# Layer 0's attention: the swapped half of the queries from ScalarE instead of two DMAs, and one transfer for the scales of a weight block

## The chip, the core and the metric

The kernel runs on one core of a Trainium2 chip as a single program. Inside the core five engines work in parallel, each on its own in-order list of instructions: TensorE (PE, matrix products), VectorE (DVE), ScalarE (ACT), GpSimd (POOL) and SyncE (SP), which here does nothing but issue DMA transfers. The engines meet only at semaphores. The metric is the device time of one execution in microseconds (us), as the median of several runs.

## What is computed

The program has two layers. Both add a gated residual to their input. The change lies in layer 0, in the attention and in the preparation of the packed weights that runs beside it:

```python
# layer 0, x: [1, 2048, 256]
xn = layernorm(x)
q = (xn' @ Wq) in 16 heads of 128;  k, v = one shared head each      # xn' = a second layernorm, times gamma
q = q * cos + rotate_half(q) * sin;  k = k * cos + rotate_half(k) * sin
# rotate_half(t) = concatenate([-t[..., 64:], t[..., :64]])
s = softmax(causal(q @ k.T * 128 ** -0.5)) @ v @ Wo
W = table[4-bit code] * scales        # gate, up and down weights, one scale per 32 codes
g = silu(ffn(xn, W_gate, W_up, W_down))
x = x + s * g
# layer 1: attention with ALiBi, then 64 experts of which each token takes 8 (untouched here)
```

## The kernel before, in words

A setup phase (up to about 93 us) makes the normalized, transposed input and the rotated keys and values. Then comes `attention0_phase`, which ends near 1215 us, then `mlp0_phase`, then layer 1. The change touches `attention0_phase`, and in `layouts` the form of one input.

The attention works in **units**. A unit is one head for a pair of query tiles of 128 rows that have 17 key tiles between them (the first group of 16 units has one tile of 16 key tiles). There are 136 units in 9 groups (`GROUPS`, `UNITS`). The scores of a unit fill two pieces of 1024 columns. For each piece ScalarE takes the exponent out of PSUM (line 698), casts it to a high fp16 part (706), VectorE makes the low part (659), and SP turns the 512 KB of both parts by one DMA transpose (450) into the layout that TensorE needs as the left operand. Three units later (`LAG`) TensorE weighs the values with it (595), VectorE divides by the row sums (653), GpSimd splits the result into two fp16 parts (530, 531), SP turns these by a smaller transpose (457), and after three more units (`LATER`) TensorE projects them with Wo (607).

Each engine walks through the same steps `k` in a list written by hand; nothing reorders it at run time. On SP a step holds the transpose of an output, the two transposes of a unit, and from time to time other transfers. The buffers are few: three PSUM tiles `S` for scores, three buffers `probs`, five `rows` and six `PT`.

Every four units the next 4 heads' queries are made, seven units ahead (`LEAD`, `ASK`); this is called an **ask**, and there are 34 of them. TensorE computes them (48 matmuls, line 557) into one of the three `S` tiles. ScalarE copies them to `qraw` (720). The rotation needs the two halves of 64 partitions exchanged as well: SP waits for the copy and moves the halves by two DMAs into `qswap` (436). GpSimd multiplies `qraw` with cos and `qswap` with sin (500), adds them and splits the sum (505 to 508), spread over the steps two to four after the ask. The cos and sin tables of a group come by six DMAs (`load_rope`) in the ninth step of the group before.

Beside that the packed weights of the feed-forward part are decoded, in 16 blocks, one every eight units (`load_block`, `FIELDS`). SP loads 192 KB of codes into `raw` and the scales into `scl`: these by eight DMAs, each of which spreads one row of HBM over 16 partitions. VectorE cuts the fields out of `raw` in step `8b + 1` (668 to 670), and GpSimd multiplies them with the scales (516 to 521). `raw` and `scl` are single buffers: a load waits until GpSimd has counted `unpacked` up to the end of the block before.

Of the kernel before, what the change touches and what calls it, by code (L numbers as in the profile page):

```python
# [18 lines left out]
P = 128  # L19
# [4 lines left out]
CH = 512  # L24
# [11 lines left out]
NBLK = 16  # L36
# [283 lines left out]
def attention0_phase(nc, io, mem):  # L320

    with ExitStack() as ctx:
# [4 lines left out]
        NS, NP, NR, NPT = 3, 3, 5, 6  # L327
# [13 lines left out]
        qraw, qswap = sb("qraw", [P, HALF]), sb("qswap", [P, HALF])  # L341
# [4 lines left out]
        scl = sb("scl", [P, 3, P])  # L346
# [8 lines left out]
                 "y_free q_done qraw_in qraw_free q_ready rope_in rope_done raw_in scl_in fields_ready "  # L355
                 "unpacked acc_out dve pool swap_in")
        s = {n: sem(n) for n in names.split() + [f"pt_in{i}" for i in range(NPT)] + [f"ot_in{i}" for i in range(3)]}
# [64 lines left out]
        def _(sp):  # L422
# [8 lines left out]

            def swap_queries(m):
                w = CH * len(GROUPS[ASKS[m][0]])
                sp.wait_ge(s["qraw_in"], m + 1)
                for a, b in ((0, 64), (64, 0)):
                    sp.dma_start(qswap[a:a + 64, 0:w], qraw[b:b + 64, 0:w]).then_inc(s["swap_in"], 16)

            def load_block(b):
                if b >= 1:
                    sp.wait_ge(s["unpacked"], 2 * b)  # L440
                sp.dma_start(raw[:], io["packed"][b]).then_inc(s["raw_in"], 16)
                for a in range(8):
                    sp.dma_start(scl[16 * a:16 * (a + 1)],
                                 io["scales"][b, a:a + 1].broadcast_to([16, 3, P])).then_inc(s["scl_in"], 16)

# [19 lines left out]
            load_block(0)  # L465
            swap_queries(0)
            swap_queries(1)
            for k in range(STEPS + 1):
                if k - 1 in ASK:
                    swap_queries(ASK[k - 1])  # L470
                for u in weighed(k - 1):
                    turn_output(u)
                if 1 <= k <= LAST + 1:
                    for p in range(2):
                        turn(2 * (k - 1) + p)
                for g in finished(k - 1):
                    store_tiles(g)
                if k % HEADS == 8 and k // HEADS + 1 < len(GROUPS):
                    load_rope(k // HEADS + 1)
                if k % 8 == 0 and 1 <= k // 8 < NBLK:  # L480
                    load_block(k // 8)
            sp.wait_ge(s["acc_out"], 16 * NT)

        @block.gpsimd
        def _(pool):
            own = Chain(pool, s["pool"])

            def rotate(m, step):
                g = ASKS[m][0]
                w = len(GROUPS[g])  # L490
                straight, crossed = (x[:, 0:CH * w] for x in (qraw, qswap))
                high, low = (x[:, m % 3, 0:CH * w] for x in qT)
                if step == 0:
                    pool.wait_ge(s["rope_in"], TABLES[g])
                    pool.wait_ge(s["qraw_in"], m + 1)
                    pool.wait_ge(s["swap_in"], 2 * 16 * (m + 1))
                    for x, y in ((straight, cos), (crossed, sin)):
# [14 lines left out]
            def unpack(b, nib):  # L512

                if nib == 0:
                    pool.wait_ge(s["scl_in"], 8 * 16 * (b + 1))
                    own(pool.tensor_scalar(scl[:], scl[:], WSCALE * 2.0 ** 14, None, ALU.mult))
# [168 lines left out]
        def _(act):  # L685
# [29 lines left out]
            def take_queries(m):  # L715
                w = CH * len(GROUPS[ASKS[m][0]])
                act.wait_ge(s["q_done"], m + 1)
                if m > 0:
                    act.wait_ge(s["qraw_free"], m)
                act.copy(qraw[:, 0:w], S[USE["ask", m] % NS][:, 0:w]).then_inc(s["qraw_in"], 1)  # L720

# [1018 lines left out]
def layouts(a):  # L1740
# [7 lines left out]
    def col(w):  # L1748
# [9 lines left out]
        "Wq": np.concatenate([wq, wq[:1]]),  # L1758
        "packed": np.stack(packed, axis=2), "scales": np.stack(scales, axis=2),
        "Wq1": a["L1_attn_Wq"], "Wk1": a["L1_attn_Wk"], "Wv1": a["L1_attn_Wv"], "Wo1": a["L1_attn_Wo"],  # L1760
# [20 lines left out]
```

## Time and profile before

| What | Value |
|---|---|
| median of 3 runs | 2394.98 us (2389.7 to 2396.47) |
| the profiled execution: time, span of the core | 2388.77 us, 2387.0 us |
| mean granted TensorE clock | 0.933 |
| busy over the whole span | TensorE 1954.7 us (82%), VectorE 1774.5 us (74%), ScalarE 1123.5 us (47%), GpSimd 1066.1 us (45%) |
| packets of SP's DMA queue, as a share of 16 engines | 58.0% |

A profile shows one execution. Busy time is the time in which an engine had an instruction running; for a matmul its end is modelled. The DMA share of a stretch is the time that packets took there, over 16 engines; it can go over 1, since packets overlap. A row of a timeline gives the start, the duration, the engine and line, the operation with its tiles, and how many instructions were merged into it; the bracket behind it is the idle time before the first and what ended it. A tile of layer 0 may carry a later name for the same memory (`x` stands for four of the six `PT` buffers, `acc` for the query parts and the decoder's buffers). Rows of SP are the issues of transfers: their duration is the time that SP spent on them, not the transfer's own.

### The profile page before, as it was taken

Reading aid. Unit: us, or ns where it says so; the run is one execution under the profiler, and the core shown is the slowest. Engines: PE = TensorE matmul, PEld = TensorE weight load, DVE = VectorE, ACT = ScalarE, POOL = GpSimd, SP = SyncE. Lnnn points to the kernel's source line nnn. Section 1 sums busy time; section 2 is a strip of 40 time slices with the busy share of each in tenths; the row PEclk is TensorE's granted clock in tenths of the full one; section 3 lists DMA queues with packets and bytes.
Section 4 is the critical chain, followed back from the end, with each engine's and each line's share of the span. In section 5 each row is a group of like instructions: output and inputs, shape, how many; then the busy total and the mean of one; then the engine's idle time right before and its main releaser. Section 6 shows DMA issues by size and latency. Waiting matters only on the chain. (4 is left out here: it accounts for less than half of the span.)

```text
span 2387.0 us, 43348 instructions
## 1 busy us (share of the span) xinstructions
PE 1954.7 (82%) x17023; PEld 1256.7 (53%) x17023; DVE 1774.5 (74%) x2860; ACT 1123.5 (47%) x1446; POOL 1066.1 (45%) x890
## 2 busy tenths in 40 slices
PE   2588889887989899888869999675898899987677
PEld 1356667666767677676645555432334555542333
DVE  7588979797888798887847777576875555667883
ACT  1165656455555565555614444240354555554345
POOL 4446656676656677666320000264771000025651
PEclk9899999999999999999979999885899999998999
DMA  5199999999999999999981000025305534622321
GB/s 175 27 162 167 172 166 173 165 178 170 175 173 174 165 180 177 169 176 165 176 264 43 0 0 0 19 106 132 107 20 125 152 105 132 154 83 72 99 85 37
DMA packets 757641, 299.48 MB, mean 125 GB/s; under 512 B 686114, under 2 KB 741462, under 8 KB 755786
## 3 DMA queue, kind: packets, MB, share of 16 engines
q1 hardware_dynamic: 745162, 271.68, 58.0%
q0 software_dynamic: 12288, 25.21, 3.7%
q8 instruction: 125, 2.05, 0.3%
q14 instruction: 66, 0.54, 0.1%
HBM read 82.64 MB, written 46.33 MB: 54 GB/s over the span
## 5 line engine op out<-in xcount | busy, mean ns | idle before, releaser
L1552 DVE TENSOR_REDUCE s_pmax<-s_MX 128x1 f32<-128x512 f32 (+3 forms) x640 | 365.2, 606 | 182.3 <-PE s_MX L1336 87.5
L698 ACT ACTIVATE a_probs<-a_S,a_negmax 128x1024 f32<-128x1024 f32 (+7 forms) x384 | 318.7, 863 | 312.3 <-DVE a_negmax L644 215.3
L1482 ACT ACTIVATE s_PT<-s_ST 128x1024 f32<-128x1024 f32 (+3 forms) x320 | 278.9, 896 | 360.0 <-PE s_ST L1355 197.5
L659 DVE TENSOR_TENSOR a_rows<-a_probs,a_rows 128x1024 f16<-128x1024 f32 x272 | 442.8, 1667 | 3.5 <-ACT a_rows L706 3.5
L576 PE MATMUL a_S<-k_part,acc 128*128 128x512 f16 (+3 forms) x1920 | 388.8, 351 | 16.7 <-POOLq L510 10.5
L595 PE MATMUL a_O<-v_part,x 128*128 128x129 f16 x4368 | 282.6, 226 | 88.7 <-DVE a_out L653 47.1
L706 ACT CAST a_rows<-a_probs 128x1024 f16<-128x1024 f32 x272 | 278.0, 1048 | 116.0 <-DMA x<-a_rows 77.8
L595 PEld LDWEIGHTS a_O<-v_part,x 128*128 128x128 f16 x4368 | 268.1, 101 | 102.6 <-DVE a_out L653 51.4
L1229 POOL DMA_INDIRECT xT<-ye,take x128 | 131.4, 1027 | 404.7 <-DMA ye<-s_res 320.1
L1333 PE MATMUL s_MX<-s_ks,s_qs 102*128 102x512 bf16 (+3 forms) x640 | 226.3, 373 | 98.7 <-DVE s_pmax L1552 76.1
L642 DVE TENSOR_REDUCE a_piecemax<-a_S 128x1 f32<-128x1024 f32 (+7 forms) x256 | 252.9, 988 | 60.2 <-PE a_S L576 40.5
L576 PEld LDWEIGHTS a_S<-k_part,acc 128*128 128x128 f16 x1920 | 174.6, 99 | 167.7 <-POOLq L510 10.8
L1333 PEld LDWEIGHTS s_MX<-s_ks,s_qs 102*128 102x128 bf16 x640 | 61.8, 99 | 285.0 <-DVE s_pmax L1552 217.0
L530 POOL CAST a_orow<-a_out 128x256 f16<-128x256 f32 (+1 forms) x136 | 79.8, 587 | 274.3 <-DVE a_out L653 251.7
L1352 PE MATMUL s_ST<-s_qs,s_ks 105*128 105x512 bf16 (+3 forms) x640 | 184.0, 361 | 3.5 <-DMA s_qs<-md 3.1
L595 PE MATMUL a_O<-v_part,a_PT 128*128 128x129 f16 (+1 forms) x2160 | 141.7, 227 | 51.6 <-DVE a_out L653 26.7
L595 PEld LDWEIGHTS a_O<-v_part,a_PT 128*128 128x128 f16 x2160 | 133.8, 102 | 59.6 <-DVE a_out L653 29.7
L1220 POOL DMA_INDIRECT xe<-xn,send x128 | 124.9, 976 | 88.9 <-issue 88.9
L1366 PE MATMUL s_O<-s_PT,v 128*32 128x512 f32 (+3 forms) x1280 | 158.5, 569 | 0.0
L500 POOL TENSOR_TENSOR a_qraw<-a_qraw,a_cos 128x1024 f32<-128x1024 f32 (+1 forms) x34 | 81.1, 2386 | 131.4 <-DMA a_qswap<-a_qraw 131.4
L531 POOL TENSOR_TENSOR a_orow<-a_out,a_orow 128x256 f16<-128x256 f32 (+1 forms) x136 | 117.4, 863 | 10.9
L904 POOL TENSOR_TENSOR thf<-thf,acc 128x1024 f32<-128x1024 f32 x4 | 9.4, 2346 | 252.6 <-DVEq L884 252.6
(199 smaller groups left out, 3178.1 us busy)
## 6 DMA issues: line engine op xcount, KB each, us to landing
a_qswap<-a_qraw SPq DMA_DIRECT2D x60, 256.0 KB, 4.0
xe<-zeros SPq DMA_DIRECT2D x8, 1024.0 KB, 17.4
s_rows<-xe SPq DMA_DIRECT2D x32, 256.0 KB, 3.1
ye<-s_res SPq DMA_DIRECT2D x32, 256.0 KB, 2.2
s_qs<-qd SPq DMA_DIRECT2D x96, 64.0 KB
s_wg<-in_gate SPq DMA_DIRECT2D x32, 192.0 KB, 3.3
s_wu<-in_up SPq DMA_DIRECT2D x32, 192.0 KB, 3.8
s_wd<-in_down SPq DMA_DIRECT2D x32, 192.0 KB, 4.1
```

The costliest lines, as they stand in the source:

```text
L576: ins = pe.matmul(S[n % NS][:, c:c1], qT[a][:, m % 3, q0:q0 + P], mem.kT[b][:, ka:kb], start=(i == 0), stop=(i == len(HALVES) - 1 and kb < ...
L595: ins = pe.matmul(O[:, e, 0:w], PT[n % NPT][:, y * (HALF // P) + b, :], mem.v[x][:, g, 0:w], start=(g == 0 and i == 0), stop=(g == last an ...
L642: own(v.tensor_reduce(piecemax[:, r, i:i + 1], src[:, c0:c0 + k1 - k0], AX.X, ALU.max))
L659: v.tensor_tensor(rows[:, n % NR, HALF:], probs[:, n % NP, :], rows[:, n % NR, 0:HALF], ALU.subtract).then_inc(s["rows_low"], 1)
L698: ins = act.activation(probs[:, n % NP, here], S[USE["piece", n] % NS][:, here], ACT.Exp, bias=negmax[:, u % 4, e:e + 1])
L706: act.copy(rows[:, n % NR, 0:HALF], probs[:, n % NP, :]).then_inc(s["rows_high"], 1)
L1229: pool.indirect_dma_start(got[:, t % 2, k, :], None, mem.ye, bass.IndirectOffsetOnAxis(l1.take[:, t, k:k + 1], 0), bounds_check=E * CAP - ...
L1333: ins = pe.matmul(bank[:, 0:w], qs[j % NQ][0:KS, hd, P * tt:P * (tt + 1)], ks[g % 2][0:KS, hd, CH * r:CH * r + w], start=True, stop=(r < c))
L1352: ins = pe.matmul(ST[pr][:, i, q0:CH], ks[g % 2][0:KM, hd, P * kb:P * (kb + 1)], qs[j % NQ][0:KM, hd, q0:CH], start=True, stop=(kb < 4 * c))
L1366: ins = pe.matmul(O[32 * hd:32 * hd + 32, q0:CH], mem.v1[:, kb, 4 * g + hd, :], PT[:, u % 2, hd, q0:CH], start=(kb == 0), stop=(kb == 4 * ...
L1482: act.activation(PT[:, u % 2, 2 * pr:2 * pr + 2, q0:CH], ST[pr][:, :, q0:CH], ACT.Exp).then_inc(s["exp_done"], 1)
L1552: ins = v.tensor_reduce(pmax[:, j % 2, hd, tt, r:r + 1], MX[n % 2][:, 0:w], AX.X, ALU.max)
```

## The change

The swapped half is no longer made by DMA. `take_queries` on ScalarE makes three copies out of the `S` tile in place of one: `qraw` as before, and then the two halves of 64 partitions, exchanged, into `qswap`; only the last of them raises `qraw_in`. SP's `swap_queries` and its semaphore go, and GpSimd's wait for it too. The scales lie in HBM with each row repeated 16 times already, so that one DMA of 128 partitions brings them. And the load of a block is issued in the step with `k % 8 == 7` instead of the following one, `k % 8 == 0`.

```diff
-            def swap_queries(m):
-                w = CH * len(GROUPS[ASKS[m][0]])
-                sp.wait_ge(s["qraw_in"], m + 1)
-                for a, b in ((0, 64), (64, 0)):
-                    sp.dma_start(qswap[a:a + 64, 0:w], qraw[b:b + 64, 0:w]).then_inc(s["swap_in"], 16)
...
                 sp.dma_start(raw[:], io["packed"][b]).then_inc(s["raw_in"], 16)
-                for a in range(8):
-                    sp.dma_start(scl[16 * a:16 * (a + 1)],
-                                 io["scales"][b, a:a + 1].broadcast_to([16, 3, P])).then_inc(s["scl_in"], 16)
+                sp.dma_start(scl[:], io["scales"][b]).then_inc(s["scl_in"], 16)
...
             load_rope(0)
             load_block(0)
-            swap_queries(0)
-            swap_queries(1)
             for k in range(STEPS + 1):
-                if k - 1 in ASK:
-                    swap_queries(ASK[k - 1])
...
-                if k % 8 == 0 and 1 <= k // 8 < NBLK:
-                    load_block(k // 8)
+                if k % 8 == 7 and k // 8 + 1 < NBLK:
+                    load_block(k // 8 + 1)
...
                     pool.wait_ge(s["qraw_in"], m + 1)
-                    pool.wait_ge(s["swap_in"], 2 * 16 * (m + 1))
...
-                    pool.wait_ge(s["scl_in"], 8 * 16 * (b + 1))
+                    pool.wait_ge(s["scl_in"], 16 * (b + 1))
...
-                act.copy(qraw[:, 0:w], S[USE["ask", m] % NS][:, 0:w]).then_inc(s["qraw_in"], 1)
+                src = S[USE["ask", m] % NS]
+                act.copy(qraw[:, 0:w], src[:, 0:w])
+                for a, b in ((0, 64), (64, 0)):
+                    ins = act.copy(qswap[a:a + 64, 0:w], src[b:b + 64, 0:w])
+                ins.then_inc(s["qraw_in"], 1)
...
-        "packed": np.stack(packed, axis=2), "scales": np.stack(scales, axis=2),
+        "packed": np.stack(packed, axis=2), "scales": np.repeat(np.stack(scales, axis=2), 16, axis=1),
```

On SP, around the load of block 2 (the transposes of line 450 are a unit's pieces, those of 457 an output), the list reads before:

```order
L450 DMA_TRANSPOSE a_PT<-a_rows 128x16x128 x2
L457 DMA_TRANSPOSE a_oT<-a_orow 128x2x128
L450 DMA_TRANSPOSE x<-a_rows 128x16x128 x2
L441 DMA a_raw<-in_packed 128x384
L443 DMA a_scl<-in_scales 16x384 x8
L457 DMA_TRANSPOSE a_oT<-a_orow 128x2x128
L450 DMA_TRANSPOSE x<-a_rows 128x16x128 x2
L436 DMA a_qswap<-a_qraw 64x1024 x2
L457 DMA_TRANSPOSE a_oT<-a_orow 128x2x128
```

In the changed program the same place, from the same unit's transposes on (they have line 442 now, those of outputs 449):

```order
L442 DMA_TRANSPOSE a_PT<-a_rows 128x16x128 x2
L435 DMA a_raw<-in_packed 128x384
L436 DMA a_scl<-in_scales 128x384
L449 DMA_TRANSPOSE a_oT<-a_orow 128x2x128
L442 DMA_TRANSPOSE x<-a_rows 128x16x128 x2
L449 DMA_TRANSPOSE a_oT<-a_orow 128x2x128
```

The load stands ahead of one unit's transposes that were ahead of it, nine issues became two, and the two of the swap are gone.

On ScalarE, around the first ask for a pair of tiles (the casts of line 706 and the exponents of line 698 are two to a unit), the list reads before:

```order
L698 ACTIVATE a_probs<-a_S,a_negmax 128x1024 x2
L720 COPY a_qraw<-a_S 128x1024
L706 CAST a_rows<-a_probs 128x1024 x2
L698 ACTIVATE a_probs<-a_S,a_negmax 128x1024 x2
L706 CAST a_rows<-a_probs 128x1024 x2
```

And in the changed program, where the lines are 685, 708, 710 and 693:

```order
L685 ACTIVATE a_probs<-a_S,a_negmax 128x1024 x2
L708 COPY a_qraw<-a_S 128x1024
L710 COPY a_qswap<-a_S 64x1024 x2
L693 CAST a_rows<-a_probs 128x1024 x2
L685 ACTIVATE a_probs<-a_S,a_negmax 128x1024 x2
```

Two copies of 64 partitions stand ahead of the casts of the same unit and of the exponents of the next. The lists of TensorE, VectorE and GpSimd are as they were.

## Rows read from the trace of the kernel before

**Rows 1.** The page: DMA share in 40 slices of the span, in tenths

```profile
DMA  5199999999999999999981000025305534622321
```

**Rows 2.** Windows: engines' busy time, TensorE clock, DMA share, GB/s

```profile
core 0: us, PE busy (x) PEld busy (x) DVE busy (x) ACT busy (x) POOL busy (x), PEclk, DMA share, GB/s
120.00:1200.00 1080.00, 933.45 (x10790) 730.56 (x10790) 897.28 (x1142) 608.26 (x692) 674.63 (x540) 0.96 1.00 172
438.00:440.00 2.00, 0.00 (x0) 0.00 (x0) 0.00 (x0) 0.00 (x0) 0.00 (x0) 0.50 0.34 79
1141.00:1181.00 40.00, 37.61 (x393) 27.42 (x394) 32.51 (x37) 23.84 (x25) 14.56 (x17) 0.96 1.08 173
```

**Rows 3.** Timeline of SP's issues: start us, us spent, line, transfer, count

```profile
404.94 5.78 SPq L450 DMA_TRANSPOSE x<-a_rows  x2
...
435.01 0.57 SPq L428 DMA_DIRECT2D a_cos<-in_cos  x1
...
438.62 0.58 SPq L441 DMA_DIRECT2D a_raw<-in_packed  x1
439.25 3.67 SPq L443 DMA_DIRECT2D a_scl<-in_scales  x8
443.01 1.22 SPq L457 DMA_TRANSPOSE a_oT<-a_orow  x1
444.34 4.45 SPq L450 DMA_TRANSPOSE x<-a_rows  x2
448.84 1.62 SPq L436 DMA_DIRECT2D a_qswap<-a_qraw  x2
...
473.04 5.56 SPq L450 DMA_TRANSPOSE a_PT<-a_rows  x2
...
507.02 5.00 SPq L450 DMA_TRANSPOSE x<-a_rows  x2
...
535.35 5.35 SPq L450 DMA_TRANSPOSE x<-a_rows  x2
```

**Rows 4.** The same timeline, near the end of the stage

```profile
1140.86 4.93 SPq L450 DMA_TRANSPOSE x<-a_rows  x2
...
1181.75 4.59 SPq L450 DMA_TRANSPOSE x<-a_rows  x2
1186.44 1.46 SPq L457 DMA_TRANSPOSE a_oT<-a_orow  x1
1188.01 5.53 SPq L450 DMA_TRANSPOSE x<-a_rows  x2
```

**Rows 5.** Line 450: ns min/median/max, first and last start

```profile
L450 SPq DMA_TRANSPOSE x<-a_rows x182: 1332/2412/4343, 121.0 to 1204.4; - x182
```

**Rows 6.** Waits, 60 to 1260 us: us in total, times, longest

```profile
ACT a_probs L698 <- DVE a_negmax L644: 215.3, 93, 10.1
POOL a_qraw L500 <- DMA a_qswap<-a_qraw: 131.4, 34, 28.3
DVE acc L668 <- DMA a_raw<-in_packed: 93.6, 13, 11.5
```

**Rows 7.** Timeline of TensorE: an ask, then two units' weighing

```profile
425.44 2.84 PE L557 MATMUL a_S<-gxT,wq_part 128*128 128x128 f16 x48
...
1149.54 2.88 PE L595 MATMUL a_O<-v_part,x 128*128 128x129 f16 x48
...
1155.62 2.88 PE L595 MATMUL a_O<-v_part,x 128*128 128x129 f16 x48
```

**Rows 8.** Lines by form: ScalarE's copy of an ask, busy us, mean ns

```profile
L720 ACT COPY a_qraw<-a_S 128x1024 f32<-128x1024 f32 x30 | 30.4, 1012 | 44.0 <-POOLq L509 44.0
```

**Rows 9.** Timeline of VectorE: half of the keys, straight and crossed

```profile
77.94 0.69 DVE L241 TENSOR_TENSOR rope_b<-KP,sinT 64x512 f32<-64x512 f32 x1
...
79.39 0.69 DVE L244 TENSOR_TENSOR rope_a<-rope_a,rope_b 128x512 f32<-128x512 f32 x1
```

**Rows 10.** Timeline of GpSimd: the last step of block 4

```profile
407.74 1.77 POOL L521 TENSOR_TENSOR W<-acc,W 128x384 f16<-128x384 f32 x1
```

**Rows 11.** Timeline of the stage's start

```profile
96.41 0.59 ACT L720 COPY a_qraw<-a_S 128x512 f32<-128x512 f32 x1 [7.55 <-PE a_S L557]
...
100.27 10.84 SPq L436 DMA_DIRECT2D a_qswap<-a_qraw  x4
103.31 1.26 POOL L500 TENSOR_TENSOR a_qraw<-a_qraw,a_cos 128x512 f32<-128x512 f32 x1 [28.32 <-DMA a_qswap<-a_qraw]
```

More of the change, by code:

```diff
@@ L355, in attention0_phase @@
                  "y_free q_done qraw_in qraw_free q_ready rope_in rope_done raw_in scl_in fields_ready "
-                 "unpacked acc_out dve pool swap_in")
+                 "unpacked acc_out dve pool")
         s = {n: sem(n) for n in names.split() + [f"pt_in{i}" for i in range(NPT)] + [f"ot_in{i}" for i in range(3)]}
```

## The prediction, made before the changed kernel ran

> **What bounds the kernel now.** I read the slices of the page first: from slice 3 to 20, the stage of layer 0's attention, the DMA share stands at nine tenths or more in every slice [rows 1], and the window over 120 to 1200 us gives it as 1.00, while TensorE is busy 933 of 1080 us and VectorE 897 [rows 2]. So I went to the queue that feeds the DMA engines, the timeline of SP's issues. There an issue begins where the one before it ended: 438.62 + 0.58 = 439.20, and the next starts at 439.25; 439.25 + 3.67 = 442.92, and the next at 443.01 [rows 3]. SP has no idle time in the stage, so what it issues sets the pace of the stage. How fast it can go is seen near the end, where no swap, no block and no table is issued any more: the transposes of seven units start between 1140.86 and 1188.01, which is 6.74 us a unit [rows 4], at a DMA share of 1.08 [rows 2]. A transpose takes SP from 1.33 to 4.34 us [rows 5]; the spread says that SP is often held up by full DMA engines, not by its own work. TensorE at full clock needs 6.08 us a unit (1149.54 to 1155.62), and 2.84 us more for an ask [rows 7]: 4 x 6.08 + 2.84 = 27.2 us for four units, where the queue needs 4 x 6.74 = 27.0. Both stand close behind each other.
>
> What four units take now, from the starts of SP's transposes [rows 3]:
> - with a swap alone: 444.34 to 473.04 and 507.02 to 535.35, 28.7 and 28.3, say 28.5 us;
> - with a swap and a block: 473.04 to 507.02, 34.0 us;
> - with a swap, a block, the tables and a store of output: 404.94 to 444.34, 39.4 us.
>
> In the 33 fours between 121.0 [rows 5] and 1181.75 us [rows 4] there are 18, 7 and 8 of these (two of the 18 differ a little: a smaller swap, none). 18 x 28.5 + 7 x 34.0 + 8 x 39.4 = 1066 against 1060.8 us measured, so the samples are fair; the last kind I lower by 5/8 to 38.8.
>
> Why a block costs so much: its nine issues hold SP for 4.3 us, after the tables' 3.6 us in every second one (435.01 to 443.01 in all, without one transpose), and the DMA share falls to 0.34 [rows 2, 3]. VectorE stands at the same place: it waits for `raw` 13 times, 93.6 us in all, 11.5 at the longest [rows 6]. Behind that wait on VectorE stand the next output and the next row maximum, so ScalarE and TensorE stop too, and the granted clock falls from its full 2.4 GHz to 0.50 of it, 1.2 GHz, after TensorE has stood still [rows 2].
>
> **Part 1: the swap leaves SP.** 32 of the fours have one. It takes SP 1.62 us here [rows 3] and the DMA engines half a megabyte; 28.5 - 27.0 = 1.5 us is what the queue can gain. TensorE's 27.2 comes next, and neither works without gaps, so I take 27.5 for the four afterwards: a gain of 1.0 us, bounds 0 (another engine holds the four at 28.5) and 1.5. Over the 17 plain fours with a swap, 17 us.
> The rotation loses nothing: GpSimd waited 131.4 us for the swap in 34 waits [rows 6], and now gets the swapped half with the straight one. At the very start this is on the path, since the first scores wait for the first rotation: the copy started at 96.41, and GpSimd at 103.31, because SP was still issuing scales until 100.27 [rows 11]. With three copies of 0.59 it can start near 98.3: 5 us gained.
>
> Here a rule of the Trainium skill would give another sum. "DMA: Bandwidth & Descriptors", in "Latency and other measured facts", puts the effective rate of a DMA transpose at 261 GB/s. By that rate, as an estimate, a unit's 1.18 MB take 4.5 us, TensorE's 27.2 would be the bound of a four already, the swap would be hidden and Part 1 in the loop worth nothing: 17 us less. The window without any swap moved 173 GB/s at a share of 1.08 [rows 2]; there the trace disagrees.
>
> **Part 2: two more copies on ScalarE.** A copy of 128 x 1024 takes 1.012 us [rows 8]. No row shows one of 64 partitions, or one to other partitions. From below it could be 0.5 us (half the lanes), from above I know no more than a small multiple. The nearest rows are VectorE's on the keys, where 64 x 512 across the halves takes 0.69 us, no less and no more than 128 x 512 straight [rows 9]; so I take 1.01 us each, 2.0 us an ask. Queued behind them are the casts of the same unit and the exponents of the next, for which VectorE and then SP wait. ScalarE was busy 608 of 1080 us [rows 2] and waited 215.3 us for VectorE's maxima at the exponents that come next [rows 6], so most of it falls into idle time. Cost: bounds 0 and 2 us an ask (64 us in all), taken as 0.1, so 3 us. The `S` tile is held 2 us longer; it is the third one in turn, and its next user comes two units later, so no one waits for that.
>
> **Part 3: the block.** Seven of the eight scale issues go, about 3.2 us of SP at 3.67/8 each; the load of codes and scales then takes SP about 1.2 us. The bytes stay. It also comes a whole unit sooner, and ahead of the tables instead of behind them: 7 us sooner at least and nearly 11 where there are tables, against waits of at most 11.5 and 7.2 on average. I expect VectorE's wait to be nearly gone. The new place adds no wait on SP: it needs the block before to be unpacked, and GpSimd ended block 4 at 409.51 [rows 10], where block 5 was loaded at 438.62 [rows 3]; 11 us sooner is still 427. What is left is 1.4 us a block, between 0 (hidden) and 2.2 (384 KB at 173 GB/s): a four with a block goes to 27.5 + 1.4 = 28.9, a gain of 5.1 us, 7 times, 36 us. Where the tables come too, they still take 3.6 us of SP, less what the engines have queued; I take 3.0, bounds 1 and 3.6, and 1.0 for the store: 27.5 + 1.4 + 3.0 + 1.0 = 32.9 against 38.8, a gain of 5.9 us, 8 times, 47 us. The late one is then no longer a load: it is TensorE or VectorE, whose 897 us are the next floor.
>
> **The sum.** 17 + 5 - 3 + 36 + 47 = 102 us. The profiled execution took 2388.8 us with 1.8 us around its span, which gives 2286.8. It lies 6 us under the median of the runs, so I set the time between, at **2289 us**. The stage's transposes, 121.0 to 1204.4 before, should take about 985 us instead of 1083.
>
> **Rivals.**
> - *Only the bytes count* (0.14). If the 16 engines' work is the bound throughout, merged issues give nothing, for the scales' bytes stay; only the swap's go: 32 x 1.5 + 5 = 53 us, 2337. For it speaks the share of 1.00, against it the 0.34 beside the block's issues [rows 2]. The skill has this rule: "DMA: Bandwidth & Descriptors", "Issuing engines are not separate DMA queues", calls the time to initiate a DMA usually small beside the DMA itself. The trace disagrees at this place, 4.3 us of issues for 384 KB.
> - *VectorE is the next bound* (0.12). It is busy 83% of the stage [rows 2], partly stretched by GpSimd's work beside it. Then a plain four stays at 28.5, a block's goes to 30 and the tables' to 34: 0 + 28 + 38 + 5 = 71 us, 2319.
> - *The holes close altogether* (0.10). With no stall the fours come to 27.2, 27.9 and 30: 22 + 43 + 70 + 5 = 140 us, 2250.
> - *Slower, by ScalarE* (0.04). If a crossed copy of 64 partitions takes much longer than a straight one, the ask's two copies delay the next exponents. From the place in the list some 2 us an ask have idle time; the break-even is 102/32 = 3.2 us more, so copies of about 2.6 us each. At 4 us each it would be (8 - 2) x 32 = 192 us lost, 2289 + 192 = 2481. Against it: the crossed rows of VectorE [rows 9].
> - My forecast has the remaining 0.60, with a range of its own from 2268 to 2315.
>
> **Range and chances.** 2258 to 2335: below it lies half of the closed holes, above it most of the first rival and the slower case, 0.05 + 0.08 + 0.04 and the outermost of mine, 0.2 in all. A measurement of this kernel can tell 0.3%, 7 us, from no change. All cases but one are faster by far more; no change needs a slower ScalarE just at its break-even. Faster 0.94, same 0.02, slower 0.04.
>
> **What would show it.** VectorE's wait for `raw` under 20 us in all; SP's fours at 27 to 28, 29 and 33 us; the DMA share not under 0.5 beside a block; copies of 64 x 1024 near 1.0 us; GpSimd's wait at the first rotation step now for ScalarE, and short; no difference from `mlp0_phase` on. I am wrong if the plain fours stay above 28.3 (then another engine held them), if transposes get longer by what the issues lost (then the engines bound it), or if the exponents after an ask start later by the two copies.

## The result, and the profile after

| | before | after |
|---|---|---|
| median (lowest to highest), us | 2394.18 (2389.7 to 2396.47), 4 runs | 2317.22 (2312.04 to 2318.99), 4 runs |
| the profiled execution: time, span | 2388.77, 2387.0 | 2312.04, 2309.9 |
| mean granted TensorE clock | 0.933 | 0.941 |
| transposes of the stage (line 450, now 442), first to last start | 121.0 to 1204.4 | 116.5 to 1128.7 |
| outputs of the stage (line 457, now 449), last start | 1214.4 | 1138.3 |

The ratio of the medians is 0.9677, 95% interval 0.9656 to 0.9698. The kernel is 77 us faster, inside the range, where 102 were forecast. The span fell by 77.1 us, and the last output of the stage starts 76.1 us sooner, so the difference lies in this stage. The time is not that of my likeliest case, 2289 (2268 to 2315), but that of the rival *VectorE is the next bound*, 2319.

The slices of the page of the changed kernel, VectorE's busy share and the DMA share:

```profile
DVE  7699999999999999999387776596865555667883
DMA  5099999999999999999850000217117444622331
```

Two windows of the changed kernel, the inner part of the stage and one stretch with a block and its neighbours (columns as in rows 2):

```profile
120.00:1100.00 980.00, 897.01 (x10556) 707.24 (x10555) 948.46 (x1118) 647.35 (x739) 635.41 (x531) 0.98 0.98 168
440.00:500.00 60.00, 54.62 (x659) 44.16 (x657) 58.68 (x68) 38.47 (x46) 41.00 (x33) 0.97 0.97 161
```

The DMA share alone would still say what it said before, nine tenths in every slice. But now VectorE has nine tenths there too: it is busy 948 of 980 us, 97%, and 58.7 of 60 us around a block, where 83% stood before [rows 2]. A share of packets close to 1 doesn't show that the queue bounds; SP's own issues tell more. In the changed kernel:

```profile
436.95 4.62 SPq L442 DMA_TRANSPOSE a_PT<-a_rows  x2
...
456.36 1.19 SPq L435 DMA_DIRECT2D a_raw<-in_packed  x1
457.60 0.42 SPq L436 DMA_DIRECT2D a_scl<-in_scales  x1
...
467.08 5.57 SPq L442 DMA_TRANSPOSE x<-a_rows  x2
...
479.84 1.22 SPq L449 DMA_TRANSPOSE a_oT<-a_orow  x1
482.35 5.27 SPq L442 DMA_TRANSPOSE a_PT<-a_rows  x2
...
498.18 5.08 SPq L442 DMA_TRANSPOSE x<-a_rows  x2
...
532.22 5.64 SPq L442 DMA_TRANSPOSE a_PT<-a_rows  x2
...
559.67 5.07 SPq L442 DMA_TRANSPOSE x<-a_rows  x2
```

The load of a block takes SP 1.61 us (1.19 + 0.42) where it took 4.25 [rows 3]. The four with the block takes 30.1 us (436.95 to 467.08), one with block, tables and store 34.0 (498.18 to 532.22), the plain ones 31.1 and 27.5 (467.08 to 498.18, 532.22 to 559.67). And SP now stands idle: one issue ends at 479.84 + 1.22 = 481.06, and the next starts at 482.35, since the rows that it is to turn are not there. Before, it had no such hole [rows 3]. SP's own waits between 115 and 1215 us, two rows of before and then one of the change:

```profile
SPq L450 <- PE a_O L595: 141.4, 106, 4.2
SPq L449 <- DVE a_rows L659: 0.6, 2, 0.3
...
SPq L441 <- DVE a_rows L646: 65.8, 74, 2.1
```

Before, SP waited twice for a low part at this place, in the change 74 times. The first row tells what the issues alone do not: SP waited for TensorE's weighing, which frees the `PT` buffers, 141.4 us in all, inside rows that touch each other.

What fills VectorE is one line. The lines by form of the changed kernel (60 to 1200 us), the low parts and what the change touched (a row gives the busy us in all and the mean ns of one, then the idle time before it):

```profile
L646 DVE TENSOR_TENSOR a_rows<-a_probs,a_rows 128x1024 f16<-128x1024 f32 x272 | 535.5, 2008 | 3.4 <-ACT a_rows L693 2.5
L629 DVE TENSOR_REDUCE a_piecemax<-a_S 128x1 f32<-128x1024 f32 x144 | 175.2, 1217 | 23.4 <-PE a_S L563 18.9 <-PE a_S L566 3.9
L487 POOL TENSOR_TENSOR a_qswap<-a_qswap,a_sin 128x1024 f32<-128x1024 f32 x30 | 96.4, 3214 | 2.3
L487 POOL TENSOR_TENSOR a_qraw<-a_qraw,a_cos 128x1024 f32<-128x1024 f32 x30 | 70.6, 2353 | 7.6 <-POOL a_orow L518 7.6
L710 ACT COPY a_qswap<-a_S 64x1024 f32<-64x1024 f32 x60 | 60.3, 1006 | 0.7
L708 ACT COPY a_qraw<-a_S 128x1024 f32<-128x1024 f32 x30 | 30.3, 1011 | 0.0
```

The same view of the kernel before:

```profile
L659 DVE TENSOR_TENSOR a_rows<-a_probs,a_rows 128x1024 f16<-128x1024 f32 x272 | 442.8, 1667 | 3.5 <-ACT a_rows L706 3.5
L642 DVE TENSOR_REDUCE a_piecemax<-a_S 128x1 f32<-128x1024 f32 x144 | 175.4, 1218 | 45.1 <-PE a_S L576 40.5 <-PE a_S L579 3.3
L500 POOL TENSOR_TENSOR a_qswap<-a_qswap,a_sin 128x1024 f32<-128x1024 f32 x30 | 78.4, 2612 | 2.3
L500 POOL TENSOR_TENSOR a_qraw<-a_qraw,a_cos 128x1024 f32<-128x1024 f32 x30 | 74.8, 2494 | 92.0 <-DMA a_qswap<-a_qraw 92.0
```

The same 272 low parts take 535.5 us in place of 442.8: 2.01 us each, not 1.67. They read two tiles of SBUF. VectorE's row maxima, which read PSUM, kept their 1.22 us. On GpSimd the sin product grew from 2.61 to 3.21 us as well. One line's spread in the changed kernel, the low parts (ns min/median/max, first and last start):

```profile
L646 DVE TENSOR_TENSOR a_rows<-a_probs,a_rows x272: 1209/2051/3381, 115.3 to 1118.7; 128x1024 f16<-128x1024 f32 x136
```

One low part takes between 1.21 and 3.38 us for the same work, so something beside it decides. The timeline of VectorE and GpSimd in the changed kernel, at a slow pair:

```profile
446.81 0.67 POOL L518 TENSOR_TENSOR a_orow<-a_out,a_orow 128x256 f16<-128x256 f32 x1
447.72 2.36 POOL L487 TENSOR_TENSOR a_qraw<-a_qraw,a_cos 128x1024 f32<-128x1024 f32 x1 [0.24 <-POOL a_orow L518]
...
448.83 5.64 DVE L646 TENSOR_TENSOR a_rows<-a_probs,a_rows 128x1024 f16<-128x1024 f32 x2
450.16 3.22 POOL L487 TENSOR_TENSOR a_qswap<-a_qswap,a_sin 128x1024 f32<-128x1024 f32 x1
```

The products start right behind the split of an output, run from 447.72 to 453.38, and lie beside both low parts (448.83 to 454.47), which take 5.64 us instead of twice 1.21. What a low part loses depends on which of the two began first. Two more stretches of the same timeline, with windows that hold one low part each:

```profile
463.79 2.13 POOL L495 TENSOR_TENSOR acc<-a_qraw,acc 128x1024 f16<-128x1024 f32 x1 [0.18 <-POOL a_orow L518]
464.90 2.10 DVE L646 TENSOR_TENSOR a_rows<-a_probs,a_rows 128x1024 f16<-128x1024 f32 x1
...
472.78 1.22 DVE L646 TENSOR_TENSOR a_rows<-a_probs,a_rows 128x1024 f16<-128x1024 f32 x1
472.88 1.90 POOL L505 TENSOR_TENSOR acc<-acc,a_scl 128x384 f32<-128x384 f16 x1
```

The first low part begins while GpSimd subtracts, and ends at 467.00, 1.08 us behind the subtraction's end at 465.92. The second begins 0.10 us ahead of a product of the decoder and keeps its 1.22 us. Counted over all 272 low parts of the changed kernel (two pieces of 1024 columns to a unit, so 16 key tiles and not 17), 57 begin while GpSimd runs nothing, and take 1.21 or 1.22 us; 197 begin beside a GpSimd instruction and end 1.08 to 1.11 us behind its end; the other 18 begin in the last 0.09 us of one and take 1.21 to 1.23. The products with cos and sin do the same: of the 60 of full size, 30 begin beside a low part and end 2.20 to 2.22 us behind it, and the other 30 take 2.34 to 2.36 us. So whichever begins second waits until the first is done. The time over 1.215 us, by what GpSimd ran when the low part began, is in us:

| GpSimd's work | before | the change |
|---|---|---|
| the products with cos and sin | 55 | 109 |
| the later steps of the rotation | 36 | 83 |
| the decoder | 23 | 24 |
| the splits of outputs | 9 | 0 |
| together | 123 | 216 |

The same place of the kernel before:

```profile
455.67 1.22 DVE L642 TENSOR_REDUCE a_piecemax<-a_S 128x1 f32<-128x1024 f32 x1 [0.31 <-PE a_S L576]
455.83 2.35 POOL L500 TENSOR_TENSOR a_qraw<-a_qraw,a_cos 128x1024 f32<-128x1024 f32 x1 [4.17 <-DMA a_qswap<-a_qraw]
...
458.26 2.35 POOL L500 TENSOR_TENSOR a_qswap<-a_qswap,a_sin 128x1024 f32<-128x1024 f32 x1
458.56 4.47 DVE L659 TENSOR_TENSOR a_rows<-a_probs,a_rows 128x1024 f16<-128x1024 f32 x2
```

There GpSimd sat 4.17 us for the swap, and the first product fell beside the maxima; only the second met a low part. Last, the waits of the changed kernel:

```profile
POOL a_orow L517 <- DVE a_out L640: 269.1, 91, 6.6
ACT a_probs L685 <- DVE a_negmax L631: 170.2, 99, 5.2
ACT a_probs L685 <- DVE a_rows L646: 153.5, 97, 3.1
PE a_O L582 <- DVE a_out L640: 55.7, 29, 3.2
POOL a_qraw L487 <- ACT a_qswap L710: 25.4, 2, 23.3
ACT a_rows L693 <- DMA x<-a_rows: 10.1, 9, 2.4
ACT a_qraw L708 <- POOLq L496: 6.2, 1, 6.2
```

VectorE's wait for `raw` and GpSimd's for the swap [rows 6] are gone. Now three engines wait for VectorE, and hardly any for a transpose. (GpSimd's 23.3 us are the idle time before the stage's first rotation.)

### The profile page after: what moved, and what is told of

It reads as the page before. It is cut to its first block and busy times, and to the rows that moved or that the text cites. A ratio compares the mean times of both kernels' runs of the same rounds, so it can differ in the third digit from the quotient of the medians.

```text
span 2309.9 us, 43236 instructions
## 1 busy us (share of the span) xinstructions
PE 1940.3 (84%) x17023; PEld 1247.8 (54%) x17023; DVE 1845.9 (80%) x2860; ACT 1180.9 (51%) x1514; POOL 1032.9 (45%) x890
## 5 line engine op out<-in xcount | busy, mean ns | idle before, releaser
L646 DVE TENSOR_TENSOR a_rows<-a_probs,a_rows 128x1024 f16<-128x1024 f32 x272 | 535.5, 2008 | 3.4 <-ACT a_rows L693 2.5
L582 PE MATMUL a_O<-v_part,x 128*128 128x129 f16 x4368 | 275.3, 224 | 44.1 <-DVE a_out L640 35.3
L1324 PE MATMUL s_MX<-s_ks,s_qs 102*128 102x512 bf16 (+3 forms) x640 | 228.2, 376 | 96.7 <-DVE s_pmax L1543 76.5
L693 ACT CAST a_rows<-a_probs 128x1024 f16<-128x1024 f32 x272 | 271.8, 1048 | 17.3 <-DMA x<-a_rows 10.1
L629 DVE TENSOR_REDUCE a_piecemax<-a_S 128x1 f32<-128x1024 f32 (+7 forms) x256 | 252.7, 987 | 28.9 <-PE a_S L563 18.9
L517 POOL CAST a_orow<-a_out 128x256 f16<-128x256 f32 (+1 forms) x136 | 52.3, 385 | 328.4 <-DVE a_out L640 269.1
L582 PE MATMUL a_O<-v_part,a_PT 128*128 128x129 f16 (+1 forms) x2160 | 136.2, 224 | 26.5 <-DVE a_out L640 20.4
L594 PE MATMUL a_Y<-wo_part,a_oT 128*128 128x256 f16 x768 | 106.4, 273 | 13.5 <-ACT a_ybuf L700 9.6
L796 PE MATMUL F<-W,hid_part 128*128 128x256 f16 x768 | 98.7, 281 | 21.1 <-DVE hid_part L851 21.1
```

The source lines that it names most:

```text
L582: ins = pe.matmul(O[:, e, 0:w], PT[n % NPT][:, y * (HALF // P) + b, :], mem.v[x][:, g, 0:w], start=(g == 0 and i == 0), stop=(g == last an ...
L629: own(v.tensor_reduce(piecemax[:, r, i:i + 1], src[:, c0:c0 + k1 - k0], AX.X, ALU.max))
L646: v.tensor_tensor(rows[:, n % NR, HALF:], probs[:, n % NP, :], rows[:, n % NR, 0:HALF], ALU.subtract).then_inc(s["rows_low"], 1)
L693: act.copy(rows[:, n % NR, 0:HALF], probs[:, n % NP, :]).then_inc(s["rows_high"], 1)
L1324: ins = pe.matmul(bank[:, 0:w], qs[j % NQ][0:KS, hd, P * tt:P * (tt + 1)], ks[g % 2][0:KS, hd, CH * r:CH * r + w], start=True, stop=(r < c))
```

## The experiments

Theory A: the change did to SP's queue what it should, but the two products on GpSimd, freed from the wait for the swap, now fall beside VectorE's low parts and stretch them, and VectorE has become the bound. (By the table above the products are 54 of the 93 us that were added, the rest of the rotation 47.) Its main rival, C: the longer stay of ScalarE in an ask holds up the chain. Of the block's part, theory P says that the time of SP's issues counted, theory Q that VectorE's wait for `raw` did. Ratios are to the kernel before, timed beside each run (medians 2391.3 to 2393.1); a difference between two runs is one of their medians.

**The two parts apart.** First the block's edits alone, with the swap left on SP:

```diff
-                for a in range(8):
-                    sp.dma_start(scl[16 * a:16 * (a + 1)], io["scales"][b, a:a + 1]...
+                sp.dma_start(scl[:], io["scales"][b]).then_inc(s["scl_in"], 16)
...
-                if k % 8 == 0 and 1 <= k // 8 < NBLK:
-                    load_block(k // 8)
+                if k % 8 == 7 and k // 8 + 1 < NBLK:
+                    load_block(k // 8 + 1)
```

> The kernel before with the block's part of the change alone: scales in one transfer, load one unit sooner; the swap stays on the DMA queue. In the changed kernel VectorE is busy 963 of 1000 us and its low parts of the probabilities take 2.01 us each instead of 1.67; of their time more lies beside GpSimd's cos and sin products. Theory A (VectorE is the next bound, stretched by GpSimd's products, which start sooner once the swap no longer holds them back): here the products still wait for the swap's DMA, so the low parts stay near 1.7 us, the stall for the codes goes, and the time is 2310 to 2330, so that the swap's part adds under 10 us on top. Theory B (the DMA engines' work alone bounds the stage): merged issues give nothing, 2385 to 2395. Theory C (ScalarE's two extra copies cost what is missing): without them this kernel is faster than the changed one by 15 us or more, under 2302.

2341.31 us, ratio 0.9775 (0.975 to 0.9799): 52 us gained, less than expected. Then the swap's edits alone, with eight transfers of scales at the old place:

```diff
-                for a, b in ((0, 64), (64, 0)):
-                    sp.dma_start(qswap[a:a + 64, 0:w], qraw[b:b + 64, 0:w])...
...
+                for a, b in ((0, 64), (64, 0)):
+                    ins = act.copy(qswap[a:a + 64, 0:w], src[b:b + 64, 0:w])
```

> The changed kernel with the block's loads as before: eight transfers of scales, issued in the later step. Theory A: the stall of VectorE for the codes stays at 60 us or more, the fours without a block shrink only a little, the low parts of the probabilities take 1.9 us or more; 2365 to 2385. Theory B: the swap's bytes are all that counts, so this is as fast as the changed kernel, 2312 to 2325. Theory C: the copies eat the gain of the swap, 2390 or more.

2353.52 us, 0.9832 (0.9807 to 0.9857): 40 us gained, more than expected; VectorE's stall for the codes came out at 37.0 us where 60 or more were expected. Apart they give 52 + 40 = 92 us, together 77: some 15 us are lost between them. The low parts' line of the block alone:

```profile
L657 DVE TENSOR_TENSOR a_rows<-a_probs,a_rows 128x1024 f16<-128x1024 f32 x272 | 463.6, 1742 | 11.2 <-ACT a_rows L704 11.2
```

And of the swap alone, with its wait for the codes:

```profile
L648 DVE TENSOR_TENSOR a_rows<-a_probs,a_rows 128x1024 f16<-128x1024 f32 x272 | 537.5, 2015 | 3.5 <-ACT a_rows L695 3.1
L657 DVE TENSOR_SCALAR acc<-a_raw 128x384 uint16<-128x384 uint16 x32 | 11.2, 351 | 37.0 <-DMA a_raw<-in_packed 37.0
```

With the swap's part alone the stretch is there in full, although SP's holes around the blocks are still open; with the block's part alone GpSimd waits 132.5 us for the swap as before, and most of it stays away.

**No products.** The changed kernel without GpSimd's cos and sin products, so that the two halves of the queries are added as they are:

```diff
-                            own(pool.tensor_tensor(x4, x4, y4, ALU.mult))
```

> The changed kernel without GpSimd's two products with cos and sin, so that the queries are not rotated rightly; everything else is issued as before. Theory A: VectorE's low parts fall from 2.01 to 1.7 us or less, VectorE saves 60 to 95 us in the stage, and the time falls until the DMA queue or TensorE bounds it again, 2245 to 2285. Theory B: no DMA is changed, so 2312 to 2322. Theory C: ScalarE's work is the same, so 2310 to 2322.

2266.69 us, 0.9465 (0.9441 to 0.9488), 50 us less than with them, although the one wait for them in the change was of 6.2 us. Its low parts:

```profile
L645 DVE TENSOR_TENSOR a_rows<-a_probs,a_rows 128x1024 f16<-128x1024 f32 x272 | 392.6, 1480 | 17.0 <-ACT a_rows L692 17.0
```

They fall to 1.48 us, VectorE to 827.7 of 980 us, and ScalarE waits for transposes again (70.9 us for those into `x`, 10.1 in the full change).

**ScalarE.** The crossed copies made twice:

```diff
+                for a, b in ((0, 64), (64, 0)):
+                    act.copy(qswap[a:a + 64, 0:w], src[b:b + 64, 0:w]).then_inc(s["again"], 1)
+                act.wait_ge(s["again"], 2 * (m + 1))
                 for a, b in ((0, 64), (64, 0)):
                     ins = act.copy(qswap[a:a + 64, 0:w], src[b:b + 64, 0:w])
```

> The changed kernel with the two crossed copies on ScalarE made twice, the second pair after the first has ended: 2.0 us or a little more of ScalarE an ask, 64 us in all. Theory A (VectorE, stretched by GpSimd's products, is the bound): ScalarE has idle time there, 0 to 15 us slower than the changed kernel, 2315 to 2332. Theory C (the copies are on the path): the second pair costs what the first did, 25 us or more, 2340 or more.

2355.93 us, 0.9837 (0.9809 to 0.9864): 39 us slower than the change, a miss for A and in C's range. One wait shows where the second pair comes through:

```profile
DVE a_rows L646 <- ACT a_rows L693: 55.0, 31, 2.2
```

VectorE stood 31 times, 55 us in all, for the casts queued behind the copies; in the full change this wait is 2.5 us. So the idle time that hides a pair is used up by the first. To see what that one costs, it was left out, with `qswap` zeroed once, so that the swapped half is missing from the queries:

```diff
-                for a, b in ((0, 64), (64, 0)):
-                    ins = act.copy(qswap[a:a + 64, 0:w], src[b:b + 64, 0:w])
-                ins.then_inc(s["qraw_in"], 1)
+                act.copy(qraw[:, 0:w], src[:, 0:w]).then_inc(s["qraw_in"], 1)
```

> The changed kernel without the two crossed copies on ScalarE: GpSimd multiplies a buffer that was set to zero once, so the queries lack the rotated half; nothing else differs. Making the pair twice cost 39 us. Theory C (the copies are on the path already): without them 20 us or more are gained, 2296 or less, with VectorE's low parts as long as before. Theory A (VectorE is the bound and the first pair falls into ScalarE's idle time; only the second pair ran out of it): 0 to 8 us, 2308 or more.

2313.88 us, 0.9668 (0.9647 to 0.969): 3 us less than the change, within the runs' spread. The low parts keep 2.01 us. C is out for the change as it is.

**The block's part, edit by edit.** One transfer for the scales, at the old place:

```diff
-                for a in range(8):
-                    sp.dma_start(scl[16 * a:16 * (a + 1)], io["scales"][b, a:a + 1]...
+                sp.dma_start(scl[:], io["scales"][b]).then_inc(s["scl_in"], 16)
```

> The kernel before with the scales of a block in one transfer, issued in the same step as before; nothing else. Merging and moving together (the block's part alone) took 52 us off. Theory P (a block costs by the time that SP spends on its issues): seven issues of 0.46 us fewer a block, 15 blocks, some 45 us: 2340 to 2352. Theory Q (a block costs by VectorE's stall for the codes, which come late): the codes come no sooner, since they are issued ahead of the scales, so the stall stays over 60 us and the time is 2375 to 2392.

2357.62 us, 0.9851 (0.9834 to 0.9867): 34 us gained, less than the 45 of P, whose range it misses by 6 us, and more than Q allows, with VectorE still waiting 41.1 us for `raw`. (Its low parts got longer, see below.) And the earlier place with the eight transfers kept:

```diff
-                if k % 8 == 0 and 1 <= k // 8 < NBLK:
-                    load_block(k // 8)
+                if k % 8 == 7 and k // 8 + 1 < NBLK:
+                    load_block(k // 8 + 1)
```

> The kernel before with the block's load issued one unit sooner, the scales still in eight transfers. Theory P: SP issues as much as before, so 2375 to 2392. Theory Q: VectorE's stall for the codes falls under 20 us, and with it goes most of the 52 us: 2340 to 2355.

2395.38 us, 1.0009 (0.9993 to 1.0026), 10 runs: nothing. The decoder's line, with its idle time:

```profile
L668 DVE TENSOR_SCALAR acc<-a_raw 128x384 uint16<-128x384 uint16 x32 | 23.8, 743 | 1.7 <-DMA a_raw<-in_packed 1.5
```

And its waits:

```profile
ACT a_rows L706 <- DMA x<-a_rows: 151.5, 65, 6.1
POOL a_qraw L500 <- DMA a_qswap<-a_qraw: 180.6, 34, 28.3
```

VectorE's wait for the codes fell from 93.6 us [rows 6] to 1.5, and the time stayed: the nine issues still hold SP, and what stood behind them, transposes and swaps, comes as much later as the codes come sooner. ScalarE's wait for transposes into `x` grew from 77.8 to 151.5 us, GpSimd's wait for the swap from 131.4 to 180.6. P holds in kind, Q falls: the stall was a sign of SP's lost time, not a cost of its own. Only with the merged transfer is the earlier place worth something, 52 - 34 = 18 us; part of that may be the low parts, 1.74 us where the merged transfer alone has 2.04.

Side by side, these runs also show what theory A says of the low parts:

| kernel | GpSimd's wait for the swap, us | products beside low parts, us | one low part, us |
|---|---|---|---|
| earlier place alone | 180.6 | 83 | 1.66 |
| before | 131.4 | 79 | 1.67 |
| block's edits | 132.5 | 95 | 1.74 |
| one transfer alone | 40.6 | 156 | 2.04 |
| swap's edits | none | 149 | 2.02 |
| the change | none | 149 | 2.01 |

In these kernels, where GpSimd keeps its order, its products lie beside low parts for some 80 to 95 us while it waits long for the swap, and for some 150 when it waits little; with the swap still on SP too (the fourth row).

**The products elsewhere.** If A holds, the change should gain when the products run at another time. First, the first step of the rotation behind the low parts, by one wait:

```diff
+                    if m >= 2:
+                        pool.wait_ge(s["rows_low"], 2 * (max(0, first_unit(m) - LEAD) + 2))
```

> The changed kernel, with GpSimd's products with cos and sin held back until VectorE has made the low parts of that step, so that they begin beside its row maxima, which read PSUM; no work is added or taken away. Theory A: it is the overlap in time that stretches VectorE, so the low parts fall from 2.01 to about 1.75 us, VectorE saves some 50 us, and the time is 2275 to 2305. Theory D (GpSimd's work stretches VectorE wherever it lies, or GpSimd being late costs as much as the overlap): the low parts stay at 1.9 us or more, or the time at 2312 or more.

2315.99 us, 0.967 (0.9654 to 0.9686), no gain and so a miss for A, although the low parts fell to 1.55 us. A new wait took its place:

```profile
ACT a_qraw L710 <- POOLq L498: 114.6, 29, 6.2
```

The rotation now ends so late that ScalarE, with a single `qraw` and `qswap`, waits for them 29 times (once in the change, 6.2 us), with casts and exponents behind it. That mixed two effects. So the same wait was put ahead of GpSimd's own work instead: the products start behind a unit's low parts, and the output's split comes after them:

```diff
+                if k - 2 in ASK:
+                    pool.wait_ge(s["rows_low"], 2 * (k - 1))
+                    rotate(ASK[k - 2], 0)
                 for u in weighed(k - 1):
                     split_output(u)
-                for step in range(3):
+                for step in range(1, 3):
```

> The changed kernel with GpSimd's two products moved ahead of the split of the output in the same step, and held until VectorE has ended the low parts of the step before. So they begin with VectorE's row maxima, a unit sooner than in the run that held them back, and ScalarE need not wait for the buffers. No work is added. Theory A: the low parts take 1.5 to 1.7 us, ScalarE's wait for the buffers stays under 20 us, and the time is 2275 to 2302. Theory D (the overlap doesn't set the time): 2310 or more, though the low parts are shorter.

2298.98 us, 0.9609 (0.9589 to 0.963): 18 us less than the change, as expected, though the low parts take 1.80 us and not 1.5 to 1.7. ScalarE has no new wait. Last, all long work of GpSimd (three steps of rotation and the decoder) ahead of the split:

```diff
-                for u in weighed(k - 1):
-                    split_output(u)
-                for step in range(3):
-                    if k - 2 - step in ASK:
-                        rotate(ASK[k - 2 - step], step)
+                steps = [x for x in range(3) if k - 2 - x in ASK]
+                if 2 <= k <= LAST + 2 and (steps or k - 1 in FIELDS):
+                    pool.wait_ge(s["rows_low"], 2 * (k - 1))
+                for step in steps:
+                    rotate(ASK[k - 2 - step], step)
                 if k - 1 in FIELDS:
                     unpack(*FIELDS[k - 1])
+                for u in weighed(k - 1):
+                    split_output(u)
```

> As the run with the products first, but every piece of GpSimd's rotation and decoding begins with VectorE's row maxima, and the split of the output comes last in each step. Theory A: the low parts take 1.4 to 1.6 us, and the time is equal or up to 15 us lower than with the products first, 2265 to 2300, unless the outputs' split comes too late for SP. Theory D: 2310 or more.

**2278.56 us**, 0.9528 (0.9508 to 0.9547): 39 us less than the change (36 by the ratios) and 113 less than before, the fastest version here. Its window:

```profile
120.00:1100.00 980.00, 921.45 (x10887) 727.32 (x10886) 834.24 (x1141) 666.78 (x752) 684.25 (x541) 0.98 1.02 174
```

Its low parts, by lines:

```profile
L648 DVE TENSOR_TENSOR a_rows<-a_probs,a_rows 128x1024 f16<-128x1024 f32 x272 | 386.6, 1460 | 15.2 <-ACT a_rows L695 15.2
```

And its wait for transposes:

```profile
ACT a_rows L695 <- DMA x<-a_rows: 80.9, 48, 5.6
```

The low parts take 387 us in place of 535, VectorE is busy 834 of 980 us, the DMA share is at 1.02, and ScalarE waits for transposes as before the change (80.9 and 77.8 us into `x`): VectorE is no longer the bound. Whether it is the queue or TensorE, busy 921 of the 980 us, is not separated: SP's wait for TensorE's weighing is back as well, 146.9 us. No bytes, no issues and no arithmetic differ from the change, only GpSimd's order and the wait that holds it.

**Is it the order alone?** The same order on the kernel before, the first step of the rotation left behind the split, since it waits for the swap (the same short edit, with steps 1 and 2 and the decoder moved):

> The kernel before, its swap and its block as they were, with GpSimd's later rotation steps and decoding moved ahead of the split and held for VectorE's low parts, as in the fastest run so far (the products stay behind the split, since they wait for the swap). Theory A: before the change the queue of SP bounds the stage, so shorter low parts give nothing: 2383 to 2397, though they fall from 1.67 us to 1.5 or less. Theory E (GpSimd's order is worth as much without the change, and the change has no part in it): 2365 or less.

2418.86 us, 1.0113 (1.0079 to 1.0148): 1% slower, a miss for both, and the low parts grew to 1.83 us where 1.5 or less were expected: 59 us of them are now waits behind the rotation's sum, 10 before. A new wait of GpSimd comes with it:

```profile
POOL a_scl L516 <- DMA a_scl<-in_scales: 149.8, 15, 15.5
```

The decoder, now ahead of the split, waits 149.8 us for the late scales, and the output stands behind it. Therefore again on the block's edits, where the scales are there in time:

> The same order of GpSimd with the block's part of the change alone; the swap stays on the DMA queue. It lacks only the swap's part of the fastest run (2278.6). Theory A: without the stretch of VectorE the swap's part is worth what the queue loses by it, 1.5 to 2.2 us an ask and 5 us at the start, 50 to 75 us, so 2328 to 2352, near the run with the block alone (2341). Theory E: 2300 or less.

2355.99 us, 0.9851 (0.9816 to 0.9887), 15 us slower than the block's edits alone. The low parts stayed at 1.74 us, and GpSimd waited 188.2 us for the swap. Why it is slower, and not the same, stays open. With the swap on SP, as much of the order as can be had brings nothing; but in neither run did the low parts get shorter, so what shorter ones would be worth there is not tested. From here to the fastest run, which takes the swap off SP and puts the products first as well, it is 2355.99 - 2278.56 = 77 us; in GpSimd's old order the swap's part is worth 24 (2341.31 - 2317.22).

## Why the prediction was right, and where it was off

What four units take, in us: means over the starts of SP's transposes at every fourth unit, sorted by what SP issues between them (18 plain fours, 7 with a block, 8 with block and tables; the rows of SP above hold one or two of each).

| kind | before | forecast | swap alone | block alone | the change | GpSimd's long work first |
|---|---|---|---|---|---|---|
| plain | 28.83 | 27.5 | 27.17 | 28.81 | 28.49 | 26.96 |
| block | 33.97 | 28.9 | 33.52 | 30.50 | 29.72 | 28.71 |
| block and tables | 38.00 | 32.9 | 37.75 | 35.44 | 33.56 | 33.20 |

- **The bound of before was read rightly, its proof too simply.** SP's issues counted beside the bytes: merging them alone gave 34 us. The rival *Only the bytes count* falls by that. But that SP "has no idle time", since its rows touch, doesn't follow: 141.4 us in them are put down to TensorE's weighing, where the prediction saw only full DMA engines.
- **Part 1, the swap: the step that failed.** The start came out as forecast, first transpose at 116.5 for 121.0, 4.5 us for 5. But the plain fours, for which I took 27.5 between the bounds, stayed at 28.49, over the 28.3 that the prediction named as its sign of being wrong: 18 x 0.34 = 6 us came instead of 17. The text says "the rotation loses nothing", since GpSimd gets the swapped half sooner. It does, and that is the harm: its products and the steps behind them then run beside the low parts. The rival named VectorE as "partly stretched by GpSimd's work beside it", yet I held its 897 us for a given floor; they grew by 93 us in one line.
  The mean of the plain fours hides two kinds. Without the first group and the last two fours, those behind a four with tables take 27.3 us in the change and those behind one with a block alone 30.3. On VectorE, from low part to low part of every fourth unit, all kinds take 30.1 to 30.9 us in the mean, whatever SP issues in them. VectorE sets that pace: behind the tables SP's first transpose starts 5.8 us after its unit's first low part, elsewhere 2.2 to 2.7, and the short fours are SP catching up. So the 27.17 with the swap alone don't mean less stretch: the eight low parts of a plain four take 16.6 us there, as in the change.
- **Part 2, ScalarE.** Right: 1.006 us a copy where 1.01 was taken, and 3 us in all, a difference within the runs' spread. The idle time that hides a pair is gone with one more: that cost 39 us, 39/32 = 1.2 of its 2.0 us an ask. The rival *Slower, by ScalarE* counted every microsecond over the first pair as lost, which is somewhat too much.
- **Part 3, the block.** Right in kind: the wait for `raw` went from 93.6 us to nothing, SP's part to 1.6 us. 7 x 4.25 = 30 us came for 36, 8 x 4.44 = 36 for 47. Of these last 11, 8 x 0.8 = 6 are my sample of before (38.8 taken, 38.00 the mean).
- **The sum.** 4.5 + 6 + 30 + 36 = 76.5 us, against 77.1 of the span. With GpSimd's long work out of the way the fours come to 26.96, 28.71 and 33.20, close to the forecast or under it, and the kernel to 2278.56, 10 us under 2289. So the steps on SP were sized well, and the 39 us between 2317 and 2279 went into VectorE's stretched low parts. That GpSimd's place in time does it is shown by the run without products, by the two new orders, and one by one by the low parts' ends. In the last order 66 us over 1.215 are left of the 216: 30 behind products, 20 behind the rotation's later steps, none behind the decoder, 16 behind splits. How many of the 39 us each of these moves is worth is not shown, since they moved together.
- **What was luck.** The rival's fours, 28.5, 30 and 34, came out as 28.49, 29.72 and 33.56, and its time within 2 us. But it had a chance of 0.12 and held VectorE's work for given, which then grew by 93 us in one line; that its number came out so closely is in part luck.

The Trainium skill has the rule that I passed over: "SBUF — State Buffer", "Who interferes with whom", says that a VectorE instruction with two SBUF inputs contends with a GpSimd instruction that reads SBUF, that the pair of ports which the two engines share is an exclusive lock, and that the order of issue decides who blocks. The trace agrees: the low parts, with two inputs in SBUF, end 1.08 to 1.11 us behind the GpSimd instruction in progress (197 of the change's 272), keep 1.21 to 1.23 us otherwise, and make the products wait in turn, while the maxima out of PSUM keep 1.22.

## What to carry to other kernels

When a wait is taken from an engine, ask not only what it will start sooner but what its work will then run beside: here work of GpSimd, an engine with idle time, took 93 us from the engine that came next, and putting it beside other instructions gave 39 us back without removing anything. Where two engines wait for each other's instructions, look at which begins first. A stall that vanishes without a gain (93.6 us here) was the image of the queue's lost time; look at what the queue does in it. And two edits that each gain alone don't add up where they meet the next bound: cost the second against the engine that the first one uncovers.

## What the runs showed of the hardware

- VectorE's difference of two SBUF tiles of 128x1024 (fp32 and fp16 in, fp16 out) takes 1.21 to 1.23 us. If it begins while a GpSimd instruction on SBUF is in progress, it ends 1.08 to 1.11 us behind that one (197 times in the change), 3.38 us at the longest; a GpSimd product of 128x1024 takes 2.35 us, and ends 2.2 us behind a low part that began first. A maximum of the same size out of PSUM takes 1.22 us either way.
- ScalarE copies 64 partitions x 1024 out of PSUM to the other half of the partitions in 1.006 us, as long as 128 x 1024 straight, 1.011.
- One transfer of 128 partitions in place of eight of 16 took SP 0.42 us in place of 3.67 [rows 3].
